# Surface flow stage: mixed derivatives as filters of the copied uy, H's numerator summed by identity matmuls, tiles paired side by side

## The diff under test

The mixed derivative uxy (B) and uyy (C) are no longer made from u: TensorE filters the copied uy (the field q), with the taps of ux and of uy, in the slot after the one that made q. H's numerator, the sum of three products Ha, Hc and mB, is now summed in PSUM by three matmuls with an identity matrix, in place of two accumulating DMAs. Three phases a slot write two PSUM tensors of four banks in turn; each phase has matmuls that cross the row halves (from u, into CROSS) and straight ones (from q or the products, into DIAG), issued side by side: p and old B, q and the H sum of an older unit, A and old C. The crossed fields lie with their halves exchanged, which the last addition into u undoes. One copy then takes a crossed and a straight field together, one clip clips both, and one product makes two (Ha with Hc, mB with nK). K and H are clipped after the factors alpha and beta times 0.01, and K is added to H by an accumulating DMA in place of a VectorE product. The pipeline has one slot more.

```diff
@@ -583,8 +583,7 @@
         "ux": ([1, 2, 1], 8, (-1, 1)),
         "uy": ([-1, 0, 1], 8, (1, 2)),
         "uxx": ([1, 4, 6, 4, 1], 64, (1, -2)),
-        "uxy": ([-1, -2, 0, 2, 1], 64, (-1, -2, 2, 1)),
-        "uyy": ([1, 0, -2, 0, 1], 64, (1, 4, 6)),
+        "one": ([1], 1, (1,)),
     }
     mats = []
     for taps, div, weights in profiles.values():
@@ -620,17 +619,13 @@
     NM = mats.shape[1]
     EPS = 1e-6
     DT = 0.01
-    TAPS = {
-        "p": [(-1, 0), (1, 1)],
-        "q": [(-1, 2), (0, 3), (1, 2)],
-        "A": [(-2, 4), (0, 5), (2, 4)],
-        "B": [(-2, 6), (-1, 7), (1, 8), (2, 9)],
-        "C": [(-2, 10), (-1, 11), (0, 12), (1, 11), (2, 10)],
-    }
-    ORDER = "BpAqC"
+    TW = 2 * W
+    UX = [(-1, 0), (1, 1)]
+    UY = [(-1, 2), (0, 3), (1, 2)]
+    UXX = [(-2, 4), (0, 5), (2, 4)]
+    ONE = 6
     TOP = [OWN * b for b in range(KT)]
...
@@ -639,8 +634,8 @@
     LOW, HIGH = slice(0, R), slice(R, P)
-    TILES = [(0, LOW, LOW), (0, HIGH, HIGH), (1, LOW, HIGH), (1, HIGH, LOW)]
-    HALVES = [(0, slice(0, P), slice(0, P)), (1, LOW, HIGH), (1, HIGH, LOW)]
+    CROSSED = [(LOW, HIGH), (HIGH, LOW)]
+    STRAIGHT = [(LOW, LOW), (HIGH, HIGH)]
     def unit0(j):
...
+        D_FIELDS = ["m", "q0", "q1", "p0", "p1", "A0", "A1", "B0", "B1", "C0", "C1"]
+        R_FIELDS = ["q20", "q21", "p20", "p21", "Ha0", "Ha1", "Hc0", "Hc1", "mB0", "mB1",
+                    "nK0", "nK1", "B2", "rK0", "rK1", "rH0", "rH1"]
+        deriv = sb("surf_deriv", [P, len(D_FIELDS), TW + 2])
+        rest = sb("surf_rest", [P, len(R_FIELDS), TW])
+        ds = sb("surf_ds", [P, 2, W + 4])
+        ps = [ctx.enter_context(nc.psum_tensor(f"surf_ps{i}", [P, 2, 2, W], F32)) for i in range(2)]
...
+        def place(name, par):
+            names, t, pad = (D_FIELDS, deriv, 1) if name in "mqpABC" else (R_FIELDS, rest, 0)
+            return names.index(name if name in ("m", "B2") else f"{name}{par}"), t, pad
+        def field(name, par=0, rows=slice(0, P), lo=0, n=TW):
+            i, t, pad = place(name, par)
+            return t[rows, i, pad + lo:pad + lo + n]
+        def pair(a, pa, b, pb):
+            (i, t, pad), (j, _, _) = place(a, pa), place(b, pb)
+            return t[:, i:j + 1:j - i, pad:pad + TW]
+        def made_in(s, phase):
+            return ps[(s + phase) % 2]
         def flat(ap):
             return ap.rearrange("p t w -> p (t w)")
+        def sides(t):
+            return t[:, :, :, :].rearrange("p s t w -> p s (t w)")
+        CROSS, DIAG = 0, 1
+        def every_slot(slot, eng, last):
+            for s in range(8):
+                slot(s, s % 2)
+            with eng.Fori(8, TOTAL, 2) as s:
+                slot(s, 0)
+                slot(s + 1, 1)
+            for s in range(TOTAL, last):
+                slot(s, s % 2)
         block = ctx.enter_context(nc.Block())
...
+            def run(dst, crossed, straight):
+                (taps, k), (terms, fields) = crossed, straight
+                n = max(len(taps), len(terms))
+                for i in range(n):
+                    for t in range(2):
+                        if taps:
+                            off, mat = taps[i]
+                            for rows, out in CROSSED:
+                                mm = pe.matmul(dst[out, CROSS, t, :], matf[rows, mat, :], u[rows, k, t, off + 2:off + 2 + W],
+                                               start=(i == 0), stop=(i == n - 1))
+                        if terms:
+                            off, mat = terms[i]
+                            for rows, out in STRAIGHT:
+                                mm = pe.matmul(dst[out, DIAG, t, :], matf[rows, mat, :],
+                                               field(*fields[i], rows=rows, lo=t * W + off, n=W),
+                                               start=(i == 0), stop=(i == n - 1))
+                return mm
+            def slot(s, k, par):
+                o = 1 - par
+                new = not isinstance(s, int) or s < TOTAL
+                old = not isinstance(s, int) or 1 <= s <= TOTAL
+                total = not isinstance(s, int) or 3 <= s <= TOTAL + 2
+                none = ([], None)
+                q_old = [("q", o)] * 3
+                if new or old:
+                    if new:
+                        pe.wait_ge(unit_ready, s + 1)
+                    wait(pe, copied_q, s)
+                    wait(pe, h_made, s - 3)
                     pe.sem_inc(taps_begun, 1)
+                    run(made_in(par, 0), (UX, k) if new else none, (UX, q_old) if old else none).then_inc(made_pb, 1)
+                if new or total:
+                    wait(pe, copied_ac, s if new or old else TOTAL + 1)
+                    if total:
+                        wait(pe, h_made, s - 4)
+                        wait(pe, mbnk_done, s - 2)
+                    pe.sem_inc(taps_begun, 1)
+                    run(made_in(par, 1), (UY, k) if new else none,
+                        ([(0, ONE)] * 3, [("Ha", o), ("Hc", o), ("mB", o)]) if total else none).then_inc(made_qn, 1)
+                if new or old:
+                    wait(pe, copied_pb, s + 1)
+                    pe.sem_inc(taps_begun, 1)
+                    run(made_in(par, 2), (UXX, k) if new else none, (UY, q_old) if old else none).then_inc(made_ac, 1)
+            for s in range(2 * UNITS):
+                slot(s, s % UNITS, s % 2)
+            with pe.Fori(2 * UNITS, TOTAL, 6 * UNITS) as s:
+                for k in range(6 * UNITS):
+                    slot(s + k, k % UNITS, k % 2)
+            for s in range(TOTAL, TOTAL + 3):
+                slot(s, s % UNITS, s % 2)
...
         @block.scalar
         def _(act):
             act.preload_act_table_set("natural_log_exp_and_others")
+            def copy(par, phase, crossed, straight):
+                src = made_in(par, phase)
+                if crossed and straight:
+                    return act.activation(pair(*crossed, *straight), sides(src), ACT.Copy)
+                side, f = (CROSS, crossed) if crossed else (DIAG, straight)
+                return act.activation(field(*f), flat(src[:, side, :, :]), ACT.Copy)
+            def slot(s, par):
                 o = 1 - par
+                if here(s - 1) or here(s - 2):
+                    act.wait_ge(made_ac, s)
+                    wait(act, mbnk_done, s - 2)
+                    copy(o, 2, ("A", o) if here(s - 1) else None, ("C", par) if here(s - 2) else None).then_inc(copied_ac, 1)
+                if here(s - 2):
+                    act.wait_ge(clipped_q, s - 1)
+                    act.activation(pair("q2", par, "p2", par), pair("q", par, "p", par), ACT.Square).then_inc(squared_qp, 1)
+                if here(s - 3):
+                    act.wait_ge(g_sum, (s - 2) * 16)
+                    wait(act, ds_clipped, s - 4)
+                    act.activation(field("rH", o), field("q2", o), ACT.Ln, bias=1.0 + EPS).then_inc(g_ln, 1)
+                if here(s) or here(s - 1):
+                    act.wait_ge(made_pb, s + 1)
+                    if here(s - 2):
+                        wait(act, squared_qp, s - 1)
+                    wait(act, m_done, min(s - 1, TOTAL) if isinstance(s, int) else s - 1)
+                    copy(par, 0, ("p", par) if here(s) else None, ("B", o) if here(s - 1) else None).then_inc(copied_pb, 1)
+                if here(s - 3):
+                    act.wait_ge(g_ln, s - 2)
+                    act.activation(field("rH", o), field("rH", o), ACT.Exp, scale=1.5).then_inc(g_pow, 1)
+                if here(s - 2):
+                    act.wait_ge(clipped_pb, s)
+                    wait(act, nk_sum, (s - 2) * 16)
+                    act.activation(field("B2"), field("B", par), ACT.Square).then_inc(squared_b, 1)
+                if here(s - 3):
+                    act.wait_ge(g_pow, s - 2)
+                    act.activation(field("rH", o), field("rH", o), ACT.Ln, bias=EPS, scale=2.0).then_inc(pow_ln, 1)
+                    act.wait_ge(pow_ln, s - 2)
+                    act.activation(field("rH", o), field("rH", o), ACT.Exp, scale=-1.0).then_inc(rh_done, 1)
+                if here(s):
+                    act.wait_ge(made_qn, s + 1)
+                    copy(par, 1, ("q", par), None).then_inc(copied_q, 1)
+                if here(s - 3):
+                    act.activation(field("rK", o), field("q2", o), ACT.Square, bias=1.0).then_inc(den_squared, 1)
+                    act.wait_ge(den_squared, s - 2)
+                    act.activation(field("rK", o), field("rK", o), ACT.Ln, bias=EPS).then_inc(den_ln, 1)
+                    act.wait_ge(den_ln, s - 2)
+                    act.activation(field("rK", o), field("rK", o), ACT.Exp, scale=-1.0).then_inc(rk_done, 1)
+            every_slot(slot, act, TOTAL + 3)
...
         @block.gpsimd
         def _(pool):
+            def slot(s, par):
+                if here(s - 4):
+                    pool.wait_ge(k_clipped, s - 3)
+                    pool.wait_ge(h_clipped, s - 3)
```

(121 more changed lines are left out.)

159 lines of the change are left out of this document (12 added, 147 removed).

## The computation

```python
SOBEL_X = array([[-1, 0, 1], [-2, 0, 2], [-1, 0, 1]]) / 8
SOBEL_Y = array([[-1, -2, -1], [0, 0, 0], [1, 2, 1]]) / 8

def step(u):
    ux, uy = dwconv(u, SOBEL_X), dwconv(u, SOBEL_Y)
    uxx, uxy, uyy = dwconv(ux, SOBEL_X), dwconv(ux, SOBEL_Y), dwconv(uy, SOBEL_Y)
    ux, uy, uxx, uxy, uyy = (clip(t, -10, 10) for t in (ux, uy, uxx, uxy, uyy))
    g2 = ux * ux + uy * uy
    denK = maximum(1 + g2, 1e-6)
    K = clip((uxx * uyy - uxy * uxy) / (denK * denK + 1e-6), -5, 5)
    denH = sqrt(1 + g2 + 1e-6)
    H = ((1 + uy * uy) * uxx - 2 * ux * uy * uxy + (1 + ux * ux) * uyy) / (2 * denH ** 3 + 1e-6)
    H = clip(H, -5, 5)
    u = u + 0.01 * clip(abs(alpha) * K + abs(beta) * H, -1, 1)
    return pad(u[:, :, 1:-1, 1:-1], 1, mode='edge')   # 10 steps, then 0.7 * u + 0.3 * x
```

## Baseline

| | before |
|---|---|
| median of 3 runs | 28633.24 us (28626.09 to 28653.85) |
| profiled execution, span | 28645.9 us |
| TensorE (PE) busy | 26744.7 us (93%) |
| VectorE (DVE) busy | 23740.9 us (83%) |
| ScalarE (ACT) busy | 23103.3 us (81%) |
| GpSimd (POOL) busy, issuing DMAs | 8975.8 us (31%) |
| GpSimd's DMA queue (q0), share of 16 engines | 70.6% |

### Profiler output for the unedited kernel

How to read it: one execution, slowest core, us unless ns; L and a number is a source line. 1 busy time by engine, 2 the same in 40 slices (tenths; PEclk the granted TensorE clock), 3 DMA queues, 4 the chain that set the end, 5 groups by cost and what they waited for, 6 DMA issues and landing times. The chain is left out here.

```text
span 28645.9 us, 827717 instructions
## 1 busy us (share of the span) xinstructions
PE 26744.7 (93%) x334232; PEld 12655.2 (44%) x334232; DVE 23740.9 (83%) x26151; ACT 23103.3 (81%) x23277; POOL 8975.8 (31%) x9524
## 2 busy tenths in 40 slices
PE   8999999999989989998999899999989998999799
PEld 5666666444334433443434344334434443444455
DVE  6666666799989989998999899889989998999222
ACT  6666666799989989998999899889989998999111
POOL 0000000244434434443444344434434443444000
PEclk9999999999999999999999999999999999999899
DMA  1111111699999999999999999999999999999654
GB/s 33 32 32 32 32 32 32 126 176 176 178 177 176 177 177 178 176 176 178 176 176 178 178 176 176 180 175 176 176 178 175 176 176 179 176 176 176 119 106 90
DMA packets 1942097, 4147.74 MB, mean 145 GB/s; under 512 B 590960, under 2 KB 722544, under 8 KB 1938160
## 3 DMA queue, kind: packets, MB, share of 16 engines
q0 software_dynamic: 1196800, 3565.77, 70.6%
q1 hardware_dynamic: 701424, 469.69, 8.2%
q10 hardware_dynamic: 41088, 67.14, 1.1%
HBM read 294.41 MB, written 201.33 MB: 17 GB/s over the span
## 5 line engine op out<-in xcount | busy, mean ns | idle before, releaser
L872 PE MATMUL surf_ps<-surf_u,surf_matf 64*64 64x512 f32 x184960 | 20141.9, 593 | 1129.8 <-ACT surf_pq L895 703.1
L872 PEld LDWEIGHTS surf_ps<-surf_u,surf_matf 64*64 64x64 f32 x184960 | 8316.3, 133 | 12956.2 <-issue 12897.1
L929 ACT ACTIVATE surf_p2q<-surf_pq 128x2048 f32<-128x2048 f32 x1360 | 2599.9, 1912 | 1484.5 <-DVE surf_pq L1016 1484.5
L969 POOL DMA_DIRECT2D surf_u<-surf_ds x4080 | 3458.4, 1156 | 954.0 <-issue 483.3
L962 POOL DMA_DIRECT2D surf_p2q<-surf_p2q x1360 | 1161.3, 854 | 7773.6 <-DVE surf_Ha L1038 7280.0
L956 POOL DMA_DIRECT2D surf_nK<-surf_B x1360 | 1236.4, 909 | 6884.4 <-ACT surf_B L933 6870.3
L1051 DVE SCALAR_TENSOR_TENSOR surf_rH<-surf_Hc,surf_dt_ab,surf_rH 128x1024 f32<-128x1024 f32 x1360 | 1744.0, 1282 | 1454.7 <-DMA surf_Hc<-surf_m 1045.0
L981 POOL DMA_DIRECT2D surf_Hc<-surf_Ha x1360 | 2187.1, 1608 | 351.2 <-DVE surf_Hc L1060 344.2
L975 POOL DMA_DIRECT2D surf_Hc<-surf_m x1360 | 1466.2, 1078 | 1648.1 <-DMA surf_Hc<-surf_Ha 1521.8
L1027 DVE SCALAR_TENSOR_TENSOR surf_nK<-surf_Ac,surf_Cc 128x1024 f32<-128x1024 f32 x1360 | 1666.8, 1226 | 180.6
L1021 DVE SCALAR_TENSOR_TENSOR surf_ds<-surf_nK,surf_dt_ab,surf_rH 128x1024 f32<-128x1024 f32 x1360 | 1731.0, 1273 | 0.3
(11 more groups left out here) (107 smaller groups left out, 39009.4 us busy)
## 6 DMA issues: line engine op xcount, KB each, us to landing
surf_p2q<-surf_p2q POOLq DMA_DIRECT2D x1360, 512.0 KB, 11.3
surf_Hc<-surf_Ha POOLq DMA_DIRECT2D x1360, 512.0 KB, 13.4
surf_nK<-surf_B POOLq DMA_DIRECT2D x1360, 512.0 KB, 9.6
surf_Hc<-surf_m POOLq DMA_DIRECT2D x1360, 512.0 KB, 11.5
surf_u<-surf_ds POOLq DMA_DIRECT2D x1360, 256.0 KB, 5.7
surf_u<-surf_ds POOLq DMA_DIRECT2D x2720, 128.0 KB, 9.6
att_xin<-in_x SPq DMA_DIRECT2D x2048, 41.2 KB, 2.1
attended<-att_out_rows SPq DMA_DIRECT2D x1024, 64.0 KB, 2.0
```

The lines of the kernel that those rows point to most:

```text
L872: mm = pe.matmul(ps[out, t, :], matf[rows, mat, :], u[rows, k, t, off + 2:off + 2 + W], start=(i == 0), stop=(i == len(taps) - 1))
L929: act.activation(both(p2q2, par), both(pq, par), ACT.Square).then_inc(squared["pq"], 1)
L969: pool.dma_start(u[rows, k, t, 2:W + 2].rearrange("p a w -> p (a w)"), ds[found, t, :], accum_op=ALU.add).then_inc(u_added, 16)
```

## A guess before measuring

The prediction took the DMA engines as the bound before and ScalarE after: 14.1 us plus 0.4 for waits gives 14.5 us a unit, so (15.3 - 14.5) x 1360 = 1090 us off 28633, about 27550 us, range 27150 to 28250.

## Timing with the edit

Change in run time: -5.4%.

| | before | after |
|---|---|---|
| median | 28643.54 us (28626.09 to 28656.39, 4 runs) | 27096.04 us (27087.15 to 27119.04, 4 runs) |
| ratio, 95% interval | | 0.946 (0.9447 to 0.9474) |
| profiled execution, span | 28645.9 us | 27085.3 us |
| TensorE busy | 26744.7 us | 25680.5 us |
| VectorE busy | 23740.9 us | 22216.1 us |

The kernel became 1547 us faster (5.4%).

The account below looks back on a forecast made before the run.

Parts of the forecast that it names:

- The bound before: Surface stage of the old kernel: DMA engines, 99% busy, taken as the bound, with TensorE just behind at 14.8 us a unit.
- The bound after: Surface stage of the changed kernel: ScalarE, at 14.1 us a unit, becomes the fullest engine and sets the period.
- some 12.4: DMA time in us a unit forecast for the changed surface stage, with four sums of 512 KB in place of five.
- 15.3 us a unit: Unit time before, from one surface-stage step of 260 us taken as 17 units, applied to all 1360 units.
- The wait allowance: 0.4 us a unit added to ScalarE's 14.1 for waits of the five-slot pipeline with back-to-back dependent activations, giving 14.5.
- The way to the other side: Strongest counter-case: a new in-order loop does not fit in one slot; period 16 us, 29600 us; chance of slower 0.09.
- the loop named: K's clip, ds sum by DMA, ds clip: must fit one slot beside 5.8 us of VectorE work; transfer lands after 10 to 11.

## Review

### Why the prediction was right in kind and too small

**The main cause.** Before, the DMA engines set the pace of the surface stage: five accumulating sums of 512 KB a unit kept them busy 99% at 176 GB/s. The change does with four. With just one of the five sums left out of the old kernel, and nothing else, it fell from 28647 to 27608 us, with the DMA share at 83%: two thirds of the measured 1547 us. After that TensorE, VectorE and ScalarE stood within 3% of each other. Leaving out a matmul round as well gave 27436 us, where VectorE was 98.7% busy; the whole change came to 27096 us, where ScalarE was 99.3% busy. Of these last 340 us the paired copies are worth 146 and the pairing on VectorE nothing; the rest comes with the other parts of the new program, among them the product that VectorE no longer makes, which were not tested one by one. Whether the fifth sum cost its time by load alone, or also by the waits in its chain, was not separated either.

**The bound before: right.** The forecast took the DMA engines as the bound, from their share of 99%, though TensorE was busy 97% as well. Sixteen rounds of matmuls in place of seventeen in the old kernel (one tap of uyy left out) gave 28618 us, and four activations less on ScalarE (one logarithm for both powers) gave 28630 us; the kernel before, run beside them, took 28647 us, and neither differs from it clear of noise.

**The bound after: right.** ScalarE was forecast as the fullest engine at 14.1 us a unit. The same removal of four activations, worth nothing in the old kernel, made the changed one 595 us faster (26501 us), while two rounds of matmuls less (27033 us, 14.20 us a unit in place of 14.21) and unpaired work on VectorE (27096 us) left its unit as it was. The engine times of the forecast came out close: ScalarE 14.1 us a unit as forecast, TensorE 13.9 as forecast, VectorE 13.3 for 12.9, and the DMA engines 11.8 (0.83 of 14.21) for "some 12.4", which four fifths of 99% of 15.3 us don't give either: that is 12.1. The last two were not the bound and did not enter the sum.

**The sizes: the step that failed is the unit before, "15.3 us a unit", taken as the average of all 1360.** The forecast's sum was (15.3 - 14.5) x 1360 = 1090 us. The 15.3 us came from one undisturbed stretch of 260 us, and from the assumption that it held 17 units; the record count says 17.18, so 15.14 us. But the stage as a whole took 15.63 us a unit from first to last matmul (5275.9 to 26525.7 us, 21250 / 1360), since around each of the seven changes of image group the unit rose to some 19 us over 400 us. The forecast had no term for these changes. The 0.33 us by which the unit before was too short make 449 us, nearly all of the 454 us missed. The stage after averages 14.53 us, which the forecast of 14.5 met by luck, as the next paragraph shows. So the difference is 1.10 us a unit and not 0.8: 1492 us, and most of the remaining 55 us is the shorter time from the last matmul to the last edge copy (69.3 us before, 32.2 us after).

**The wait allowance: wrong in size.** The forecast added 0.4 us a unit of waits for the deeper pipeline on ScalarE's 14.1 us. In a clean stretch the unit is 14.21 us, and ScalarE is idle 0.1 us of it. What stood in for the missing 0.3 us was the excess at the changes of group, which the forecast did not have as a term: 653 us in all before and 426 after. By luck the two errors cancelled in the time after but not in the time before, and so not in the gain. In terms of clean units, the forecast gained 0.29 us a unit too little by the wait allowance and 0.16 too much by 15.3 for 15.14, and lacked the change between the two excesses.

**What the gain is made of.** The clean unit, 15.14 to 14.21 us, gives 0.93 x 1360 = 1265 us. The changes of image group give 227 us more. There the loads and stores of images meet a DMA queue that was full in the old kernel; with one sum less in the old kernel alone, the excess fell from 653 to 407 us, about as much as the change brings, so this part too comes with the sum that was taken out. (All these excesses are some 40 to 55 us smaller when records are counted by their starts; their differences stay within 10 us.)

**The way to the other side was real, but the loop named was not the first to bind.** The forecast gave slower a chance of 0.09, by the loop from K's clip through the DMA sum of K into H to the last clip (ds), which must close within one slot; for transfers of 10 to 11 us it had named 16 us a unit and 29600 us. With four sums that transfer lands in a median 5.1 us, and is read 6.9 us after its issue. With a fifth sum put into the changed kernel, the unit came to 16.1 us and the kernel to 29833 us, slower than before, although the DMA engines were then only 93% busy. That the two numbers agree with the forecast's is in part luck: the transfer named took 8.2 us and was waited for only 22 times in 1360 units, while VectorE waited for another one, the addition into u, in 60 of the 62 units of a stretch of 1000 us. With VectorE's wait for that addition moved later in its order (30031 us, 16.2 us a unit) the loop of the forecast did bind: the transfer took 9.4 us and was read as soon as it landed. So the new order depends on the DMA queue having slack, and in the change it has it.

**Pairing and the identity sums.** The paired copies are worth 146 us: with single copies the changed kernel took 27242 us. The paired clips and products of VectorE are worth nothing there. The identity matmuls that replaced two DMA sums cost TensorE nothing that could be measured: with four activations less on ScalarE, and so with TensorE as the bound, leaving out two of the three gave 26518 against 26501 us, since the six rounds that filter u on the crossed side take the same time with or without them beside. So a sum was moved from the engines that set the pace to array quadrants that stood empty.

### What to carry to other kernels

When several engines are over 90% busy, take away one piece of work from each in turn: here the same removed matmul round was worth nothing clear of noise behind the DMA engines and 172 us once they were free, and the same four activations nothing in the old kernel and 595 us in the new. Take the time of a unit from the first and last record of the stage, not from one clean stretch, and look at where the stretches differ; here the full DMA queue cost once in every unit and again where the images were loaded and stored. A transfer inside a loop that must close within one slot is cheap only as long as it lands in time, so read the landing time of that one transfer, and not the mean of its kind, and its margin before adding to the queue: one more sum raised it from 5.1 to 8.2 us here.

### What the runs showed of the hardware

Four matmuls of 64 x 64 on different quadrants of the array pass in one round, whether the straight and the crossed ones read the same tensor (17 rounds in 14.56 us, 0.86 us each, in the old kernel with four sums) or different ones (16 rounds in 13.70 us, again 0.86 us, in the new one with four activations less). A round with empty quadrants is not shorter: 128 and 112 records a unit gave 13.70 and 13.74 us. The Trainium skill ("TensorE: Matmul & The Clock Gate", "Part 3: Packing small matmuls — row/col tiling") says that such tiles run concurrently in the same array; the traces agree, since 128 records of 0.59 us each pass in 13.70 us.

In the old kernel the DMA engines moved 175 to 178 GB/s at a share of 0.99 to 1.00 in most stretches of 200 us between the changes of image group. How soon a sum of 512 KB lands depends on the load: in the old kernel a median 9.6 to 13.4 us with five sums a unit and 5.1 to 7.8 us with four, at a DMA share of 0.99 and 0.83.
